# Attention of a four-layer kernel: 96 units of one or two batches in place of 128 steps of one

**Profiler page.** How to read it: one execution, slowest core, us unless ns; L and a number is a source line. 1 busy time by engine, 2 the same in 40 slices (tenths; PEclk the granted TensorE clock), 3 DMA queues, 4 the chain that set the end, 5 groups by cost and what they waited for, 6 DMA issues and landing times. The chain is left out here.

```text
span 2342.2 us, 45646 instructions
## 1 busy us (share of the span) xinstructions
PE 2054.4 (88%) x16083; PEld 1435.0 (61%) x16083; DVE 1122.3 (48%) x3410; ACT 995.4 (42%) x2626; POOL 584.1 (25%) x972
## 2 busy tenths in 40 slices
PE   6899999977999999699968775996889999959994
PEld 3477777744677767466645544883457776736662
DVE  5388882264788834310025346116568884331112
ACT  2288882145787732111113231223667884212221
POOL 2022120067111104311105242015811111331111
PEclk9999999989999999799978885998989999979997
DMA  2274523000633220333222532641010003131113
GB/s 82 61 220 134 153 79 95 1 1 11 173 110 110 56 73 34 102 106 110 88 75 73 159 120 91 223 138 41 1 49 20 20 11 144 38 125 46 45 44 118
DMA packets 156769, 197.87 MB, mean 84 GB/s; under 512 B 15187, under 2 KB 129838, under 8 KB 156556
## 3 DMA queue, kind: packets, MB, share of 16 engines
q1 hardware_dynamic: 144940, 168.83, 23.8%
q0 software_dynamic: 11616, 26.26, 3.1%
HBM read 120.33 MB, written 88.64 MB: 89 GB/s over the span
## 5 line engine op out<-in xcount | busy, mean ns | idle before, releaser
L950 ACT ACTIVATE att_pr<-all_h,att_nmax 128x128 f32<-128x128 f32 (+3 forms) x768 | 422.1, 552 | 92.7 <-DVE att_nmax L906 91.5
L1008 PEld LDWEIGHTS att_t_ps<-all_ident,att_pr 64*128 64x128 f32 x3840 | 183.8, 139 | 108.4 <-issue 43.6
L1008 PE MATMUL att_t_ps<-all_ident,att_pr 64*128 64x64 f32 x3840 | 188.4, 223 | 10.9 <-DVE att_pt L914 10.1
L886 POOL COPY att_rexp<-att_rinv 128x512 f32<-128x512 f32 x96 | 58.6, 610 | 515.8 <-DVE att_rinv L918 515.8
L1201 PE MATMUL out_y_ps<-outw_wo,mem_qt 128*128 128x256 f32 x768 | 180.3, 389 | 0.0
L914 DVE COPY att_pt<-att_t_ps 128x256 f32<-128x256 f32 (+3 forms) x240 | 177.6, 740 | 1.0 <-PE att_t_ps L1008 1.0
L1849 PE MATMUL exp_f_h_ps<-exp_f_xs_t,cw_f_w 128*128 128x512 f32 (+1 forms) x512 | 172.1, 495 | 1.5 <-DVE exp_f_xs_t L1886 1.5
L1861 PE MATMUL exp_f_y_ps<-cw_f_w,exp_f_hid 128*128 128x256 f32 x768 | 168.4, 379 | 0.0
L1201 PEld LDWEIGHTS out_y_ps<-outw_wo,mem_qt 128*128 128x128 f32 x768 | 145.6, 194 | 25.2 <-issue 6.2
L1861 PEld LDWEIGHTS exp_f_y_ps<-cw_f_w,exp_f_hid 128*128 128x128 f32 x768 | 144.8, 190 | 19.5 <-issue 0.5
L1916 ACT ACTIVATE exp_f_hid<-exp_f_h_ps 128x512 f32<-128x512 f32 (+1 forms) x128 | 62.5, 491 | 221.1 <-PE exp_f_h_ps L1849 221.1
(11 more groups left out here) (390 smaller groups left out, 3789.4 us busy)
## 6 DMA issues: line engine op xcount, KB each, us to landing
sorted_c<-all_zero SPq DMA_DIRECT2D x8, 2056.0 KB, 13.9
sorted_f<-all_zero SPq DMA_DIRECT2D x8, 2056.0 KB, 12.1
cw_f_w<-in_L_ffn_w_dram SPq DMA_DIRECT2D x16, 1024.0 KB, 8.1
cw_f_w<-in_L_ffn_W_dram SPq DMA_DIRECT2D x16, 1024.0 KB, 8.4
com_f_rows<-expert_f SPq DMA_DIRECT2D x20, 512.0 KB, 6.8
band<-rev SPq DMA_DIRECT2D x2, 4096.0 KB, 19.6
att_bias<-band SPq DMA_DIRECT2D x32, 256.0 KB, 3.1
tw_f_wab<-in_L_ffn_w_dram SPq DMA_DIRECT2D x2, 4096.0 KB, 20.4
```

Of the source, the lines that this page charges most:

```text
L950: nc.scalar.activation(pr[p % 4][:, hh, 0:n], sc[p % 4][:, hh, 0:n], ACT.Exp, scale=-1.0, bias=nmax[:, b, q, h:h + 1], accum_out=rsum[:, b ...
L1008: last = nc.tensor.transpose(t_ps[e % 2][:, n, (q + 1) * hh + kb, :], pr[p % 4][d, hh, P * kb:P * (kb + 1)], c.ident[d, d])
```

**Timings so far.**

| what | us |
|---|---|
| median of 3 runs (lowest, highest) | 2356.52 (2354.18, 2363.85) |
| the profiled execution's own time | 2343.99 |
| span of its trace | 2342.2 |
| score matmuls of layer 0, first and last start | 104.0, 356.7 |
| of layer 1 | 582.5, 834.4 |
| of layer 3 | 1703.2, 1956.7 |
| busy: TensorE, its weight load, VectorE, ScalarE, GpSimd | 2054.4, 1435.0, 1122.3, 995.4, 584.1 |

**Computes.**

```python
def _L1_cond_ref(x, mask, g_norm, Wq, Wkv, q_scale, k_scale, null_kv, null_attn_bias, ..., Wout, g_out):
    xn = ln(x, g_norm)
    q = (xn @ Wq).reshape(b, n, HEADS, DIM_HEAD).transpose(0, 2, 1, 3)
    kv = xn @ Wkv
    k, v = (kv[..., :DIM_HEAD], kv[..., DIM_HEAD:])
    ...
    sim = jnp.einsum('bhid,bjd->bhij', q, k) * SCALE
    bias = rel_pos_bias(n, w0, b0, g0, w1, b1, g1, w2, b2, q.dtype)
    ...
    sim = sim + attn_bias
    sim = jnp.where(causal, neg, sim)
    ...
    sim = jnp.where(m, sim, neg)
    attn = jax.nn.softmax(sim, axis=-1)
    out = jnp.einsum('bhij,bjd->bhid', attn, v)
    out = out.transpose(0, 2, 1, 3).reshape(b, n, HEADS * DIM_HEAD)
    return ln(out @ Wout, g_out)
```

**Change tried.** A unit takes the place of a step. For blocks 0 and 1 (128 and 256 keys) it holds two batches side by side, so that one score bank holds 256 or 512 columns; for blocks 2 and 3 it holds one. A layer has 96 units in place of 128 steps: 2, 4, 2 and 4 for the four groups of a head pair. The mask matmul, the signal of finished scores and the copy of the turned probabilities are one for both batches; the reductions, the exponentials, the score matmuls and those with the values stay one for each batch. The lags are the same numbers, now of units. GpSimd's operations of a group stand in an order of their own by units, and the bias of layer 0 is masked three groups ahead.

```diff
@@ -782,9 +782,20 @@
 
     cosine = l != 0
     ORDER = (0, 3, 1, 2)
+    TOGETHER = (2, 2, 1, 1)
     NG = HP * QT
-    NP = NG * B
     ROUND = QT * B
+    units = [(B * (QT * i + j) + b, i, q, b, TOGETHER[q]) for i in range(HP) for j, q in enumerate(ORDER) for b in range(0, B, TOGETHER[q])]
+    NU = len(units)
+    last_of = [max(u for u in range(NU) if units[u][0] // B == G) for G in range(NG)]
+    group_after = {u: G for G, u in enumerate(last_of)}
+    turns = []
+    for u in range(NU + 3):
+        if u < NU:
+            turns.append(("unit", u))
+        if u - 2 in group_after:
+            turns.append(("sums", group_after[u - 2]))
+    turn_number = {turn: e for e, turn in enumerate(turns)}
...
-        def turn_of(p):
-
-            return p + max(0, (p - 2) // B)
+        def turn_of(u):
+
+            return turn_number["unit", u]
 
         def turn_of_sums(G):
 
-            return min((B + 1) * G + B + 2, NP + G)
+            return turn_number["sums", G]
+
+        def item(u, hh, k):
+
+            first, _, _, _, n = units[u]
+            return 2 * first + n * hh + k + 1
+
+        def items(u, hh):
+
+            return item(u, hh, units[u][4] - 1)
...
-        def pt_and_turned(p):
-
-            blocks = 2 * (steps[p][1] + 1)
-            return pt[p % 4][:, 0:P * blocks].rearrange("p (c n s) -> p c n s", n=2, s=DH), turned_tile(turn_of(p), blocks)
+        def pt_and_turned(u):
+
+            _, _, q, _, n = units[u]
+            blocks = 2 * n * (q + 1)
+            return pt[u % 4][:, 0:P * blocks].rearrange("p (c n s) -> p c n s", n=2, s=DH), turned_tile(turn_of(u), blocks)
...
-        def taken_by_vector(p):
-
-            return steps[p][1] == 0 or p % 2 == 1
+        def taken_by_vector(u):
+
+            _, _, q, b, n = units[u]
+            return q == 0 or b // n % 2 == 1
...
-            for q in ORDER[0:2]:
-                select(0, q)
-            for G in range(NG):
-                if G + 2 < NG:
-                    i, q, _ = steps[B * (G + 2)]
-                    select(i, q)
+            def null_less_max(G):
                 pool.wait_ge(s_read, 2 * B * (G + 1))
                 pool.tensor_tensor(group_ap(c.p_null, G), group_ap(nmax, G), group_ap(c.nsn, G), ALU.subtract).then_inc(null_less, 1)
+
+            def add_null(G):
                 pool.wait_ge(null_ready, G + 1)
                 pool.wait_ge(p_ready, 2 * B * (G + 1))
                 pool.tensor_tensor(group_ap(rsum, G), group_ap(rsum, G), group_ap(c.p_null, G), ALU.add).then_inc(sum_ready, 1)
+
+            def spread(G):
                 pool.wait_ge(rinv_ready, G + 1)
                 if G:
                     pool.wait_ge(turned, 2 * (turn_of_sums(G - 1) + 1))
                 pool.tensor_copy(rexp[:], group_ap(rinv, G).unsqueeze(3).to_broadcast([P, B, 2, DH])).then_inc(rexp_ready, 1)
                 pool.tensor_tensor(group_ap(c.p_null, G), group_ap(c.p_null, G), group_ap(rinv, G), ALU.mult).then_inc(null_out, 1)
+
+            for G in range(3):
+                select(*group(G))
+            for u in range(NU + 2):
+                if u - 1 in group_after:
+                    add_null(group_after[u - 1])
+                if u in group_after:
+                    null_less_max(group_after[u])
+                    if group_after[u] + 3 < NG:
+                        select(*group(group_after[u] + 3))
+                if u - 2 in group_after:
+                    spread(group_after[u - 2])
...
+            def largest(u):
+                first, i, q, b, n = units[u]
+                keys = P * (q + 1)
+                if b == 0:
                     if causal_select:
-                        dve.wait_ge(bias_ready, 2 * (p // B + 1))
-                    elif p % ROUND == 0:
+                        dve.wait_ge(bias_ready, 2 * (first // B + 1))
+                    elif first % ROUND == 0:
                         dve.wait_ge(bias_loaded[i % 2][0], 32 * (i // 2 + 1))
                 for hh in range(2):
                     h = 2 * i + hh
-                    dve.wait_ge(s_ready, 2 * p + hh + 1)
-                    if p >= 4:
-                        dve.wait_ge(p_ready, 2 * (p - 4) + hh + 1)
-
-                    nc.vector.tensor_tensor_reduce(sc[p % 4][:, hh, 0:n], s_ps[(2 * p + hh) % 3][:, 0:n], bias_ap(i, q, hh), -1.0, c.nsn[:, b, q, h:h + 1],
-                                                   ALU.add, ALU.min, nmax[:, b, q, h:h + 1]).then_inc(s_read, 1)
-
-            def take_pt(p):
-                e = turn_of(p)
+                    dve.wait_ge(s_ready, 2 * u + hh + 1)
+                    if u >= 4:
+                        dve.wait_ge(p_ready, items(u - 4, hh))
+                    for k in range(n):
+                        at = slice(keys * k, keys * (k + 1))
+                        nc.vector.tensor_tensor_reduce(sc[u % 4][:, hh, at], s_ps[(2 * u + hh) % 3][:, at], bias_ap(i, q, hh), -1.0,
+                                                       c.nsn[:, b + k, q, h:h + 1], ALU.add, ALU.min,
+                                                       nmax[:, b + k, q, h:h + 1]).then_inc(s_read, 1)
+
+            def take_pt(u):
+                e = turn_of(u)
                 dve.wait_ge(turned, 2 * (e + 1))
-                if p >= 4:
-                    dve.wait_ge(pv_done, p - 3)
-                nc.vector.tensor_copy(*pt_and_turned(p)).then_inc(t_copied[e % 2], 1)
...
+            for u in range(NU + 5):
+                if u + 1 < NU:
+                    largest(u + 1)
+                if u - 5 in group_after:
+                    put_out(group_after[u - 5])
+                if 2 <= u < NU + 2 and taken_by_vector(u - 2):
+                    take_pt(u - 2)
+                if u - 2 in group_after:
+                    invert(group_after[u - 2])
...
+            def exponentials(u):
+                first, i, q, b, n = units[u]
+                keys = P * (q + 1)
                 for hh in range(2):
                     h = 2 * i + hh
-                    a.wait_ge(s_read, 2 * p + hh + 1)
-                    if p >= 4 and hh == 0:
-                        a.wait_ge(turned, 2 * (turn_of(p - 4) + 1))
-                    nc.scalar.activation(pr[p % 4][:, hh, 0:n], sc[p % 4][:, hh, 0:n], ACT.Exp, scale=-1.0, bias=nmax[:, b, q, h:h + 1],
-                                         accum_out=rsum[:, b, q, h:h + 1]).then_inc(p_ready, 1)
+                    for k in range(n):
+                        a.wait_ge(s_read, item(u, hh, k))
+                        if u >= 4 and hh == 0 and k == 0:
+                            a.wait_ge(turned, 2 * (turn_of(u - 4) + 1))
+                        at = slice(keys * k, keys * (k + 1))
+                        nc.scalar.activation(pr[u % 4][:, hh, at], sc[u % 4][:, hh, at], ACT.Exp, scale=-1.0, bias=nmax[:, b + k, q, h:h + 1],
+                                             accum_out=rsum[:, b + k, q, h:h + 1]).then_inc(p_ready, 1)
...
+            def scores(u):
+                first, i, q, b, n = units[u]
+                keys = P * (q + 1)
                 for hh in range(2):
                     d = slice(DH * hh, DH * (hh + 1))
-                    k = 2 * p + hh
-                    if k >= 3:
-                        pe.wait_ge(s_read, k - 2)
-                    nc.tensor.matmul(s_ps[k % 3][:, 0:n], c.ones_b[d, :], c.kmask[d, b, 0:n], start=True, stop=False)
-                for hh in range(2):
-                    d = slice(DH * hh, DH * (hh + 1))
-                    k = 2 * p + hh
-                    nc.tensor.matmul(s_ps[k % 3][:, 0:n], c.qt[d, i, tok], c.kt[d, b, 0:n], start=False, stop=True).then_inc(s_ready, 1)
-
-            def turn(p):
-                q = steps[p][1]
-                e = turn_of(p)
+                    bank = 2 * u + hh
+                    if bank >= 3:
+                        pe.wait_ge(s_read, items((bank - 3) // 2, (bank - 3) % 2))
+                    nc.tensor.matmul(s_ps[bank % 3][:, 0:keys * n].rearrange("p (b n) -> p b n", b=n), c.ones_b[d, :], c.kmask[d, b:b + n, 0:keys],
+                                     start=True, stop=False)
+                for k in range(n):
+                    tok = slice(S * (b + k) + P * q, S * (b + k) + P * (q + 1))
+                    for hh in range(2):
+                        d = slice(DH * hh, DH * (hh + 1))
+                        last = nc.tensor.matmul(s_ps[(2 * u + hh) % 3][:, keys * k:keys * (k + 1)], c.qt[d, i, tok], c.kt[d, b + k, 0:keys],
+                                                start=False, stop=(k == n - 1))
+                        if k == n - 1:
+                            last.then_inc(s_ready, 1)
...
+            def turn(u):
+                _, _, q, _, n = units[u]
+                e = turn_of(u)
                 if e >= 2:
                     pe.wait_ge(t_copied[e % 2], e // 2)
                 for hh in range(2):
-                    pe.wait_ge(p_ready, 2 * p + hh + 1)
-                    for kb in range(q + 1):
```

(127 more changed lines are left out.)

**Outcome.** Change in run time: -2.4%.

The changed kernel takes 2300.74 us, the median of 4 runs (2299.63 to 2303.26), where the kernel before takes 2357.56 (2354.18 to 2363.85) beside it. The ratio is 0.9761, with 0.974 to 0.9782 as its 95% interval: 57 us less, with an interval of some 51 to 61. The forecast was 2332 us and 2304 to 2356, so the direction was right and the gain more than twice as large as forecast.

What follows compares the result with a forecast made beforehand. TensorE was taken to bound the attention stages; 2356.5 us less 24 us for fewer hand-overs, with nothing counted for merged copies or outside attention, gave about 2332 us, range 2304 to 2356.

Steps and rivals of the forecast that it cites:

- TensorE bounds the stages: Attention stages: TensorE is the limit, busy 29.39 of 30 us in layer 0 and 78.26 of 80 in layer 3; VectorE and ScalarE near 80%.
- What goes is a quarter of the hand-overs, priced by the wait rows and kept at six tenths: Attention stages: hand-over waits total about 154 us; a quarter fewer takes 38 us, of which about 24 us is gained.
- The earlier masking brings nothing by itself: Layer 0, where GpSimd masks the bias: masking it earlier gains nothing, as both layers run alike.
- That GpSimd's new order needs no price at all: GpSimd's operations in the attention stages: the prediction gave their new order no term.
- The rival, longer copies ahead of the turning: 96 group ends: 1221 ns copies before the turn cost 29 us, hand-overs return 10, giving 2375 us; chance of over 0.5% slower 0.11.

**Why the prediction was right in direction and too small.**

**The cause.** The three attention stages became 50.0 us shorter of the measured 57. Some 30 us of that is fixed time that TensorE spends on each unit of work whatever its size, 0.31 us on average for each of 96 units fewer in three layers. With two batches at once for the 256-key block alone, two units fewer in a head pair and the waiting unchanged (1.71 us a head pair for 1.70), a head pair lost 0.51 us and the kernel some 14 us, which shows this term by itself. Some 21 us is waiting, and three quarters of it went when the 128-key block was paired: with two batches at once for that block alone the kernel took 2315.75 us where before took 2353.19, though the number of units fell by as many as with the 256-key block, and a head pair waited 1.02 us for 1.70. Why the waits go there, for longer steps or for fewer signals, stays open.

**TensorE bounds the stages: held.** It is busy 78.76 of 80 us after and was 78.26 before, and splitting the merged copies again, a load on VectorE and ScalarE alone, left the time at 2303.58 us.

**What goes is a quarter of the hand-overs, priced by the wait rows and kept at six tenths: this step failed.** The prediction took 42.8 us of waits of the weight load in 210 us of layer 0 as the price of all hand-overs, let a quarter of them go, 38 us over the three stages, and kept six tenths of that, because the rest would be hidden under a busy TensorE. (Six tenths of 38 are 23 us and not 24.) The term measured some 50 us. The busy TensorE did not hide it: between the values and the next mask a step lasts 0.15 us beyond its work, and the mask's weight load stands still for 0.17 us there. The other half of the fixed time, in the turning and the scores, stands in no wait row, since a matmul's record runs past the start of the next one: four records of values last 0.44 us and the next mask starts after 0.37, of which only 0.22 grow with the work. The waits of the weight load did become about 24 us fewer over the kernel, 1.0 us a head pair, but that agreement is by luck: 0.68 of the 1.0 us is the 0.17 us of four units that are gone, and in layer 3 the wait of the turning behind VectorE's copies rose (10.0 to 12.0). High busy time was read as a reason to expect less, when it held the fixed time itself.

These are the mask matmuls of layer 0 before, by shape (count, busy us and mean ns, idle before):

```profile
L992 PE MATMUL att_s_ps<-mem0k_kmask,all_ones_b 64*128 64x512 bf16 x64 | 17.3, 401 | 1.9 <-DVE att_nmax L906 1.0
...
L992 PE MATMUL att_s_ps<-mem0k_kmask,all_ones_b 64*128 64x128 bf16 x57 | 6.7, 227 | 0.3 <-DVE att_nmax L906 0.3
```

In them 384 columns more cost 174 ns, so 128 cost 58, and 169 of the 227 ns do not grow with the columns. The ends of these rows are modelled, so this is no measurement of what a matmul takes alone. The Trainium skill, in "TensorE: Matmul & The Clock Gate", section "Step-by-step: what each phase is for", says that in a stream the drain of one matmul overlaps the fill of the next, while a matmul by itself cannot hide its drain. The same page of the Trainium skill, in section "Single matmul latency", gives 398 cycles at 2.4 GHz beyond the columns for one bf16 matmul over 128 rows, 166 ns. The 169 ns of these rows, whose matmuls have 64 rows, come close to that. That the 0.15 us between the values and the next mask consists of it, no run here shows.

**The earlier masking brings nothing by itself: held.** The new order of GpSimd with one batch in every unit took 2353.14 us against 2353.19 before. **That GpSimd's new order needs no price at all: failed.** The prediction gave it no term. With units and GpSimd's order of before the kernel took 2321.99 us and not 2300.74: with groups of two units ScalarE stood 38.4 us of layer 3 behind GpSimd. The order gains nothing alone and keeps 21 us of the gain of the units.

**The rival, longer copies ahead of the turning: did not come.** The prediction's way to a slower kernel was that the turning would wait for longer copies, at 2375 us. VectorE's copies of 128 x 1024 take 1220 ns, and the wait row of the turning behind copies rose by 2 us in layer 3. But in lengths of steps TensorE lost 0.78 us a head pair to copies where it had lost 0.84, and the step that waits most, 0.8 us, waits for a copy of the 512-key block, which had this size before as well.

The likeliest time, 2332 us, thus lacked most of the fixed time and of the waiting that went, and the range ended at 2304 because no way to a larger gain had been summed.

**What to carry to other kernels.**

Price a hand-over by start-to-start times, not by wait rows: fit the length of a phase over its sizes, and what is left at size zero is what a merged step can save, even where the engine shows as 98% busy. Merging steps pays twice where a wait goes with them, and here it was the shortest steps where that happened: 128 keys gave 36 us and 256 keys 14. And when groups become shorter in steps, look again at every in-order helper engine whose work on one group stands ahead of the next: an order that was free before cost 21 us here.

**What the runs showed that was not expected.**

Attention repeats on the chip almost to the hundredth of a microsecond: in layer 3 the same step of six head pairs in a row differed by 0.02 us at most after, so a change of 0.16 us in one step of 16 can be read from one trace, if several head pairs are read: with copies moved from VectorE to ScalarE one head pair of six was 0.27 us longer than the others. Taking 0.84 us of VectorE's work out of a 31.4 us head pair that way gave 0.16 us back in the other five, although VectorE had no idle time in that stretch's tightest step (1.73 of 1.73 us).
